# Patch stage on four row groups with its preparations moved forward; long convolution and its norm in one block

### Which function is being tuned?

```python
# patch stage
x_cat = concatenate([x.reshape(16, 250, 16), ones], -1)          # 32 features
hid = silu(x_cat @ W_h.T + b_h)                                  # 512 hidden
h = hid @ W_o.T + b_o + x_cat @ W_r.T + b_r                      # 256 channels
...
# long convolution: h = h + attn(layernorm(h))
u = _layernorm(x, ln_gamma, ln_beta)
residual = u * param_D
Lambda = -exp(Lambda_real) + 1j * exp(Lambda_imag)
C = (C_real + 1j * C_imag) * (exp(Lambda) - 1.0) / Lambda
S = exp(Lambda[:, None] * arange(250)[None, :])
K = einsum('dn,nl->dl', C, S).real
y = irfft(rfft(u_t, n=500) * rfft(K, n=500), n=500)[..., :250]
return y + residual
# MLP weights, in blocks of 32
s = maximum(max(abs(wb), -1) / 7, 1e-12); wq = clip(round(wb / s), -8, 7) * s
```

### Which lines change?

The patches and the weights that meet them are laid out four times down the 128 partitions, and each of the four hidden matmuls of a unit uses its own 32 rows and its own PSUM bank. There is one token output buffer instead of two. The patch loads are cut in three, and the order of the loads, of the weights' steps and of the other preparations moves forward; all of a unit's preparations come behind its tokens. In the convolution the norm moves into the convolution's block, unit by unit; the shift goes to GpSimd, except for unit 0; each load has its own semaphore; the hardware loops are written out.

```diff
-        hid_ps = [L.ps(f"hid_ps{s}", [P, BANK]) for s in range(3)]
-        y_ps = [L.ps(f"y_ps{s}", [TT, UT // 2, BANK]) for s in range(2)]
+        hid_ps = [L.ps(f"hid_ps{m}", [P, BANK]) for m in range(M)]
+        y_ps = L.ps("y_ps", [TT, UT // 2, BANK])
...
-        PIECES = {1: (("turn", 0), ("turn", 1)), 2: (("turn", 2), ("turn", 3)), 3: (("turn", 4), ("turn", 5)),
-                  4: (("turn", 6), ("turn", 7)), 5: (("turn", 8), ("K", 0)), 6: (("spec", 0), ("spec", 1))}
+        PIECES = {0: (("turn", 0),), 1: (("turn", 1), ("turn", 2)), 2: (("turn", 3), ("K", 0)), 3: (("turn", 4), ("spec", 0)),
+                  4: (("turn", 5), ("spec", 1)), 5: (("turn", 6), ("turn", 7)), 6: (("turn", 8),)}
...
-                for dst, name in ((patch, "tok_x"), (wh, "tok_wh"), (bh, "tok_bh"), (wo, "tok_wo"), (wr, "tok_wr")):
+                sp.dma_start(patch[:, 0:UNIT], d["tok_x"][:, 0:UNIT]).then_inc(loaded, 16)
+                for dst, name in ((wh, "tok_wh"), (bh, "tok_bh")):
                     sp.dma_start(dst[:], d[name]).then_inc(loaded, 16)
-                for n, name in enumerate(jobs):
-                    sp.dma_start(w[n][:], d[name]).then_inc(w_loaded[n], 16)
+                for dst, name in ((wo, "tok_wo"), (wr, "tok_wr")):
+                    sp.dma_start(dst[:], d[name]).then_inc(out_loaded, 16)
+                sp.dma_start(patch[:, UNIT:2 * UNIT], d["tok_x"][:, UNIT:2 * UNIT]).then_inc(patch_loaded[0], 16)
+                sp.wait_ge(out_loaded, 32)
+                sp.dma_start(w[0][:], d[jobs[0]]).then_inc(w_loaded[0], 16)
                 for dst, name in ((lre, "a3_lre"), (lim, "a3_lim"), (cre, "a3_cre"), (cim, "a3_cim")):
                     sp.dma_start(dst[:], d[name]).then_inc(ks_loaded, 16)
+                sp.dma_start(patch[:, 2 * UNIT:], d["tok_x"][:, 2 * UNIT:]).then_inc(patch_loaded[1], 16)
+                for n in (1, 2):
+                    sp.dma_start(w[n][:], d[jobs[n]]).then_inc(w_loaded[n], 16)
                 sp.dma_start(F[:], d["a3_F"]).then_inc(f_loaded, 16)
...
                     for m in range(M):
-                        n = u * M + m
-                        if n >= 3:
-                            pe.wait_ge(hid_done, n - 2)
-                        nc.tensor.matmul(hid_ps[n % 3][:, 0:UNIT], wh[:, m * P:(m + 1) * P], patch[0:mrows, u * UNIT:(u + 1) * UNIT],
+                        if u >= 1:
+                            pe.wait_ge(hid_done, (u - 1) * M + m + 1)
+                        rows = slice(ROWS * m, ROWS * m + ROWS)
+                        nc.tensor.matmul(hid_ps[m][:, 0:UNIT], wh[rows, m * P:(m + 1) * P], patch[rows, u * UNIT:(u + 1) * UNIT],
                                          start=True, stop=True).then_inc(hid_ready, 1)
...
-                    if u >= 2:
-                        pe.wait_ge(y_free, u - 1)
+                    if u == 0:
+                        pe.wait_ge(out_loaded, 32)
+                    else:
+                        pe.wait_ge(y_free, u)
...
                     if u + 1 < NU:
                         hidden(u + 1)
-                    for kind, g in PIECES.get(u, ())[:1]:
-                        prepare(kind, g)
                     tokens(u)
-                    for kind, g in PIECES.get(u, ())[1:]:
+                    for kind, g in PIECES.get(u, ()):
                         prepare(kind, g)
...
+                weights(0, 0)
+                weights(0, 1)
                 for u in range(NU):
-                    if u < 3:
-                        weights(u)
                     tokens(u)
-                    if u == 2:
+                    if u < 2:
+                        weights(1, u)
+                    if u == 0:
                         dve.wait_ge(ks_loaded, 16 * 4)
                         angles()
-                    if u == 3:
+                    if u == 1:
                         terms()
...
-        token_norm(core, "a3ln", u, gain[:], shift[:], load, loaded, 16 * 3)
...
+            @block.scalar
+            def _(act):
+                for i in range(PAIRS):
+                    act.wait_ge(rate_ready, i + 1)
+                    for t in range(i * UT, (i + 1) * UT):
+                        ins = nc.scalar.activation(u[:, t, :], h[:, t, :], ACT.Identity, bias=bias[:, t:t + 1], scale=rstd[:, t:t + 1])
+                    ins.then_inc(normed, 1)
...
                 def forward(i):
 
+                    pe.wait_ge(u_ready, i + 1)
...
+                measure(0)
+                measure(1)
+                dve.wait_ge(loaded, 16 * 2)
+                gain_unit(0)
+                dve.wait_ge(gained, 1)
+                nc.vector.tensor_tensor(u[:, unit(0), :], u[:, unit(0), :], shift[:].unsqueeze(1).broadcast_to([TT, UT, C]),
+                                        ALU.add).then_inc(u_ready, 1)
+                gain_unit(1)
+                for i in range(2, PAIRS):
+                    measure(i)
+                dve.wait_ge(K_loaded, 16 * 3)
+                for i in range(PAIRS):
                     products(i)
-                    add(i - 1)
+                    if i + 2 < PAIRS:
+                        gain_unit(i + 2)
+                    if i > 0:
+                        add(i - 1)
...
+                def shift_unit(i):
+                    pool.wait_ge(gained, i + 1)
+                    nc.gpsimd.tensor_tensor(u[:, unit(i), :], u[:, unit(i), :], shift[:].unsqueeze(1).broadcast_to([TT, UT, C]),
+                                            ALU.add).then_inc(u_ready, 1)
...
+                rates(0)
+                rates(1)
+                pool.wait_ge(loaded, 16 * 2)
+                shift_unit(1)
+                rates(2)
+                rates(3)
+                pool.wait_ge(skip_loaded, 16)
+                for i in range(PAIRS):
                     sums(i)
+                    if i + 2 < PAIRS:
+                        shift_unit(i + 2)
                     skipped(i)
+                    if i + 4 < PAIRS:
+                        rates(i + 4)
...
+    d["tok_x"] = np.concatenate([lanes] * copies)
+    d["tok_wh"] = np.concatenate([a["L0_tok_W_h"].T] * copies)
...
+    d["tok_wr"] = np.zeros((P, C), np.float32)
+    d["tok_wr"][:2 * patch] = a["L0_tok_W_r"].T
+    d["tok_wr"][3 * patch:3 * patch + 2] = a["L0_tok_b_r"], a["L0_tok_b_o"]
```

More of the change, by code:

```diff
@@ L336, in token_patches @@
     hid_w, M = d["tok_wh"].shape[1], d["tok_wh"].shape[1] // P
-    rows, mrows = d["tok_wr"].shape[0], d["tok_wh"].shape[0]
+    ROWS = P // M
     BLOCK, W_QMAX, SQUARES = 32, 7.0, 4
@@ L342, in token_patches @@
     with Layer(core, "tok") as L:
-        patch = L.sb("patch", [rows, TOK])
-        wh = L.sb("wh", [mrows, hid_w])
+        patch = L.sb("patch", [P, TOK])
+        wh = L.sb("wh", [P, hid_w])
         bh = L.sb("bh", [P, M])
         wo = L.sb("wo", [P, M, C])
-        wr = L.sb("wr", [rows, C])
+        wr = L.sb("wr", [P, C])
         hid = L.sb("hid", [P, 2, M, UNIT])
@@ L363, in token_patches @@
         KR, KR2, KI = (L.sb(n, [TT, 2, C]) for n in ("KR", "KR2", "KI"))
-        hid_ps = [L.ps(f"hid_ps{s}", [P, BANK]) for s in range(3)]
-        y_ps = [L.ps(f"y_ps{s}", [TT, UT // 2, BANK]) for s in range(2)]
+        hid_ps = [L.ps(f"hid_ps{m}", [P, BANK]) for m in range(M)]
+        y_ps = L.ps("y_ps", [TT, UT // 2, BANK])
         prep_ps = L.ps("prep_ps", [P, BANK])
         K_ps = prep_ps[0:TT, :].rearrange("p (s c) -> p s c", c=C)
-        loaded, ks_loaded, f_loaded, stored = (L.sem(n) for n in ("loaded", "ks_loaded", "f_loaded", "stored"))
+        loaded, out_loaded, ks_loaded, f_loaded, stored = (L.sem(n) for n in ("loaded", "out_loaded", "ks_loaded", "f_loaded", "stored"))
+        patch_loaded = [L.sem(f"patch_loaded{u}") for u in range(2)]
         w_loaded = [L.sem(f"w_loaded{n}") for n in range(3)]
@@ L381, in _, with store_weight @@
             def _(sp):
-                for dst, name in ((patch, "tok_x"), (wh, "tok_wh"), (bh, "tok_bh"), (wo, "tok_wo"), (wr, "tok_wr")):
+                sp.dma_start(patch[:, 0:UNIT], d["tok_x"][:, 0:UNIT]).then_inc(loaded, 16)
+                for dst, name in ((wh, "tok_wh"), (bh, "tok_bh")):
                     sp.dma_start(dst[:], d[name]).then_inc(loaded, 16)
-                for n, name in enumerate(jobs):
-                    sp.dma_start(w[n][:], d[name]).then_inc(w_loaded[n], 16)
+                for dst, name in ((wo, "tok_wo"), (wr, "tok_wr")):
[3 more added lines that the diff above has]
+                sp.dma_start(w[0][:], d[jobs[0]]).then_inc(w_loaded[0], 16)
                 for dst, name in ((lre, "a3_lre"), (lim, "a3_lim"), (cre, "a3_cre"), (cim, "a3_cim")):
                     sp.dma_start(dst[:], d[name]).then_inc(ks_loaded, 16)
+                sp.dma_start(patch[:, 2 * UNIT:], d["tok_x"][:, 2 * UNIT:]).then_inc(patch_loaded[1], 16)
+                for n in (1, 2):
+                    sp.dma_start(w[n][:], d[jobs[n]]).then_inc(w_loaded[n], 16)
                 sp.dma_start(F[:], d["a3_F"]).then_inc(f_loaded, 16)
```

(148 more changed lines are left out.)

16 lines of the change are left out of this document (9 added, 7 removed).

### What does the profiler show before the change?

How to read it: one execution, slowest core, us unless ns; L and a number is a source line. 1 busy time by engine, 2 the same in 40 slices (tenths; PEclk the granted TensorE clock), 3 DMA queues, 4 the chain that set the end, 5 groups by cost and what they waited for, 6 DMA issues and landing times. The chain is left out here.

```text
span 3569.8 us, 60077 instructions
## 1 busy us (share of the span) xinstructions
PE 3020.8 (85%) x20300; PEld 2136.6 (60%) x20301; DVE 1802.7 (50%) x3147; ACT 1353.0 (38%) x2240; POOL 922.4 (26%) x1048
## 2 busy tenths in 40 slices
PE   7979665699999788788888878899997873999997
PEld 4556354476776543346555555566664333899996
DVE  3244433588888656864455546144446655111111
ACT  2145323444545347642344434333334010334332
POOL 0010236456666300001222212100001440233332
PEclk9889768699999879999999989999998976999998
DMA  1000144100000000000000000000000013666665
GB/s 57 26 7 0 58 134 149 46 2 2 2 2 2 11 18 0 0 0 15 1 0 0 0 0 13 6 9 10 11 9 24 3 61 148 187 184 178 181 185 152
DMA packets 67711, 168.75 MB, mean 47 GB/s; under 512 B 11107, under 2 KB 42454, under 8 KB 57243
## 3 DMA queue, kind: packets, MB, share of 16 engines
q1 hardware_dynamic: 50301, 138.16, 11.5%
q0 software_dynamic: 17280, 28.85, 4.3%
HBM read 137.02 MB, written 34.06 MB: 48 GB/s over the span
## 5 line engine op out<-in xcount | busy, mean ns | idle before, releaser
L841 DVE SCALAR_TENSOR_TENSOR h<-f2ex_y_ps,f_sel,h 125x256 f32 x512 | 212.3, 477 | 279.6 <-PE f2ex_y_ps L799 279.1
L1369 PE MATMUL f3ex_hid_ps<-f3ex_xT,f3ex_w_now 128*128 128x128 f32 x2240 | 267.0, 278 | 17.8 <-DMA f3ex_w<-in_f_w_dram 17.1
L1369 PEld LDWEIGHTS f3ex_hid_ps<-f3ex_xT,f3ex_w_now 128*128 128x128 f32 x2240 | 266.4, 195 | 21.9 <-issue 18.3
L1381 PE MATMUL f3ex_y_ps<-f3ex_w,f3ex_hidT 128*128 x1120 | 253.2, 379 | 0.0
L787 PE MATMUL f2ex_hid_ps<-f_xT,f2ex_w 128*128 x512 | 227.9, 588 | 8.9 <-DMA f2ex_w<-in_f_w_dram 8.9
L799 PE MATMUL f2ex_y_ps<-f2ex_w,f2ex_hid 128*125 128x256 f32 x1024 | 231.5, 379 | 0.0
L799 PEld LDWEIGHTS f2ex_y_ps<-f2ex_w,f2ex_hid 128*125 128x125 f32 x1024 | 191.9, 187 | 55.1 <-ACT f2ex_hid L824 28.9
L1381 PEld LDWEIGHTS f3ex_y_ps<-f3ex_w,f3ex_hidT 128*128 128x128 f32 x1120 | 207.4, 190 | 25.4
L1453 ACT ACTIVATE f3ex_hidT<-f3ex_hid_ps,f_b 128x128 f32<-128x128 f32 x560 | 156.3, 375 | 173.2 <-PE f3ex_hid_ps L1369 172.8
L3366 DVE COPY_PREDICATED m_a<-m_inside,m_a_ps 128x1024 f32<-128x1024 int32 x128 | 193.8, 1577 | 34.8 <-PE m_a_ps L3142 34.4
L1347 POOL DMA_INDIRECT f_y_rows<-f3ex_y,f_target x70 | 111.0, 1586 | 332.1 <-DVE f3ex_y L1428 329.1
(11 more groups left out here) (616 smaller groups left out, 6550.2 us busy)
## 6 DMA issues: line engine op xcount, KB each, us to landing
f3ex_w_now<-in_f_w_dram SPq DMA_DIRECT2D x70, 1024.0 KB
f0ex_w_now<-in_f_w_dram SPq DMA_DIRECT2D x40, 256.0 KB
f3ex_w<-in_f_w_dram SPq DMA_DIRECT2D x1, 8192.0 KB, 28.9
f2ex_w<-in_f_w_dram SPq DMA_DIRECT2D x32, 128.0 KB, 2.1
f_x_rows<-f0p_keep SPq DMA_DIRECT2D x1, 4000.0 KB
m1ln_got<-f_y_rows SPq DMA_DIRECT2D x8, 500.0 KB
f_y_rows<-h SPq DMA_DIRECT2D x1, 4000.0 KB
f_x_rows<-f3p_keep SPq DMA_DIRECT2D x1, 4000.0 KB
```

Of the source, the lines that this page charges most:

```text
L841: ins = nc.vector.scalar_tensor_tensor(out=mine, in0=y, scalar=weight, in1=mine, op0=ALU.mult, op1=ALU.add)
L1369: ins = nc.tensor.matmul(hid_ps[at % 2][m // PER][:, m % PER, :], w1_now[:, at % W1_DEEP, k * F + m * P:k * F + (m + 1) * P], xT[:, at % 2 ...
L1381: ins = nc.tensor.matmul(y_ps[s][:], hidT[:, s, m, :], w2_sb[:, ds(e, 1), m * C:(m + 1) * C].rearrange("p a f -> p (a f)"), start=(m == 0) ...
```

### How long did it take before?

| what | value |
| --- | --- |
| time, median of 3 runs | 3569.27 us (3566.11 to 3573.22) |
| the profiled execution | 3571.7 us; its span 3569.8 us |
| busy: PE, PEld, DVE, ACT, POOL | 3020.8, 2136.6, 1802.7, 1353.0, 922.4 us |
| mean granted TensorE clock | 0.916 of full speed |
| patch stage, 22.51 to 51.20 us | PE busy 28.69 of 28.69 us, DVE 7.83, ACT 6.59 |
| patch stage, 85 to 120 us | PE busy 31.30 of 35 us, granted clock 0.78 |
| patch stage, 120 to 150 us | PE busy 30.00 of 30 us, granted clock 0.90 |
| convolution, 2750 to 2800 us | PE busy 24.01 of 50 us, DVE 32.95, ACT 15.83, POOL 20.68 |
| convolution, 2800 to 2850 us | PE busy 50.00 of 50 us, DVE 37.45, POOL 32.17 |

### Did it help?

Faster: a run takes 2.5% less time than it did.

The kernel takes 3486.27 us (median of 4 runs, 3481.46 to 3487.50) against 3571.24 us before (4 runs): a ratio of 0.9749 with a 95% interval of 0.9727 to 0.9770, so 85 us less where 57 us were forecast, and 10 us below the range. The profiled execution has a span of 3479.7 us, 90.1 us less than the one before.

A forecast was written before the change was run, and what follows sets the result against it. The prediction took the patch stage and convolution to stand alone between block ends, so gains reach the end, with TensorE setting the convolution's steady loop; 17 + 23 + 17 = 57 us, so 3512 us, 8 in 10 between 3496 and 3532.

The forecast's parts named there:

- Start: Patch stage: with two loads of a unit's size and the hidden weights first, the first matmul comes at about 9 us.
- Opening: Patch stage: still at the slow matmul rate, first output copy at about 34 instead of 51.3 us, minus 17 us.
- Units: Patch stage: the copies of units 0 and 7 lie 105 us apart instead of 128.6, minus 23 us.
- the term of the tokens: Patch stage, within the 105 us between copies: seven units at 10.3 us each for the tokens.
- Row groups: Patch stage: a unit's four hidden matmuls run beside each other on different row groups, 1.3 us instead of 3.62.
- Convolution: Convolution's start: first unit needs one gain and one shift, so matmuls begin near 2759 instead of 2776 us, minus 17 us.
- The way to the other side: Patch stage: single output buffer and preparation waits keep the slow rate, copies about 170 us apart, end 3577 us; slower 0.02.

### Why was the prediction right in direction and too small?

The main cause of the measured 85 us is the patch stage, which ends 70.5 us earlier in the trace (186.9 to 116.4 us), where 40 us were forecast. Between the two timelines this splits into three. The first matmul comes 15.5 us earlier (22.5 to 7.0). The opening, from there to the first copy, is 9.7 us shorter (28.8 to 19.1). The copies of units 0 and 7 lie 45.5 us closer (128.6 to 83.1): six units' hidden matmuls give 15.0 us of it (3.54 to 1.05 each), seven units' tokens 9.4 (10.09 to 8.74 each), TensorE's waits 4.6 (9.4 to 4.8), and stretches at the lower rate, of which none is left, some 16 (an estimate from the lengths of the same matmuls at either rate). Undoing parts one at a time bears out the larger ones: with all hidden matmuls on one row group again the stage ends 28.4 us later, with the residual matmul on 50 of the 128 rows 12.7 us later. How the 16 us of lower rate divide between the waits and the 32-row work stays open: either alone lowers the clock, and giving the kernel before four hidden banks, which takes away two of its three waits, took 6.8 us off its time and 12.3 us off the stage in one trace. The convolution gives 16.5 us, read from the traces alone since no run undoes it, and an untouched last stage 2.5 us, which no run explains.

- **Start.** The forecast put the first matmul at 9 us because the loads come in a better order. It came at 7.0 us, but the reason was mostly another. With the changed kernel's loads put back into the old order it starts at 12.4 us; with the old kernel's patches on 64 rows instead of 34, it starts at 11.6 us with the order as it was. So of the 15.5 us some 10 come from loading 64 or more rows instead of 34, and some 5 from the order. The number near the forecast is in part luck.
- **Opening.** The forecast kept the opening at the slow rate for 25 us and put the first copy at 34 us; it took 19.1 us and the copy came at 26.1. This step failed by 6 of the 8 us: the opening holds eight hidden matmuls, of units 0 and 1, and the gain of the row groups was counted for the later units alone. They took 7.8 us instead of 13.6, a wait of 2.2 us included and at the slow rate too; on one row group again they take 13.6 us and the opening 24.7. When the rate rises varies besides: with TensorE's work the same as before the opening took 28.8, 26.2 and 25.8 us in three traces, so some 3 of the 9.7 us may be chance.
- **Units.** The forecast summed the copies' distance as 105 us; it is 83.1. This step failed most, and in it the term of the tokens: taken over at 10.3 us a unit, they take 8.74, 10.9 us less over seven units. The price was that of the kernel before (10.09 in its rows), in which the residual matmul's 34 rows stood between matmuls of 128; the diff made it 128 rows, and the changes of size, 1.35 us a unit, went with it. The preparations took 10.9 us instead of 14, the waits 4.8 us and no slow stretches instead of 10 together, and the hidden matmuls 6.3 us (six units of 1.05) instead of 9.1 (seven of 1.3).
- **Row groups.** That 32-row matmuls on different row groups run beside each other was right, and read from the right row: 1.12 us against the 1.3 forecast. What was missed is that 32-row matmuls one after another can also lower the granted clock: on one row group it falls to 0.57 behind four of six such groups, and 8.4 of that run's extra 23.3 us between the copies are the lower rate.
- **Convolution.** Right, with its size: the first forward matmul was forecast some 10 us after the stage's first instruction and came 9.7 us after it; 17 us were forecast and 16.5 came. That it waits last for the load of F, 1.4 us behind the norm of unit 0, was not forecast. GpSimd's shift fits beside the loop as forecast (2.34 us each).
- **The way to the other side.** A single output buffer and back-to-back preparations were to hold the clock down. They cost 0.97 us once and 0.7 to 0.8 us five times, and the granted clock stays at 1.00 from the first copy to the last.

### What carries over to other kernels?

When a diff changes the number of rows of a matmul or of a load, its old price does not carry over: look at the weight loads' idle time next to a change of row count, and at the DMA share while the engine waits for the load. For a load that the first instruction waits for, look at its number of rows before its place in the order: here 64 rows instead of 34 gave 10.9 us of an earlier start, the new order 5. And matmuls of 32 rows one after another can cost twice, in their own time (14.9 us here) and in the clock of what follows (8.4 us).

### What did the runs show of the hardware that was not expected?

- Changing between 50 (or 34) and 128 rows within a token tile held up the weight loads by 0.33 us each way and made the tile 2.55 instead of 2.16 us, a unit of four tiles 10.09 instead of 8.74.
- A load of 34 rows and 531 KB, with its neighbours, was waited for until 22.5 us; with 64 rows and 1000 KB until 11.6 us.
- TensorE fell to its 1.2 GHz level (granted clock 0.57 in the mean of such a stretch) behind 3.6 us of 32-row matmuls with no gap over 0.77 us in four units of six, and also behind each of six added idle gaps of 2.51 to 7.06 us (0.58 behind one of 2.51). It did not fall in the changed kernel's units, whose gaps are 0.97 us at most.
- In the opening of the stage the column of the granted clock reads 1.00 while the matmuls run at half the later rate (3.62 against 1.89 us for the same eight), so there the durations tell the level and the column does not:

```profile
14.80:19.40 4.60, 4.60 (x12) 3.60 (x12) 4.43 (x6) 0.88 (x2) 0.00 (x0) 1.00 0.96 398
```
